# Attention on 64 tokens an image, two images to a tile of 128 partitions, with the class token computed once

## The chip, the cores and the metric

One NeuronCore of a Trainium2 chip (trn2) runs the whole kernel. The metric is device time in microseconds, from a run of the whole program; lower is better.

## The reference

`reference(...)` is one transformer block after a convolution-like tokenizer. The tokenizer makes, from 64 state-space systems, `h` of 64 images x 64 tokens x 512. A class token, the same 512 numbers for every image, is set before the 64 tokens, so an image has 65 rows. Then

```python
h = h + attn(layernorm(h), Wq, bq, Wk, bk, Wv, bv, Wo, bo)   # 16 heads of 32, causal mask
h = h + ffn(layernorm(h), ...)                               # 8 experts, top 2, low-rank parts
```

The mask is causal and the class token is row 0: it attends to itself alone, so its output is its own value row times `Wo`, and it is the same in all 64 images. Every other row attends to the class token and to the tokens up to itself.

## The kernel before

The program is three phases one after the other, each in its own block in which SyncE (which starts all DMAs), GpSimd, ScalarE, VectorE and TensorE have a written order of their own and meet by semaphores: `tokenizer_phase` (writes `tokens` to HBM, with the class row of every image by one DMA), `attention_phase` (reads `tokens`, writes `mixed`) and `expert_phase`. The change is in the second.

`attention_phase` works on quads of four images, `T` = 260 columns (4 x 65). For a quad, normalized rows `normed` (65 partitions an image) are turned on TensorE into columns ("xt", L850, four 65x65 transposes for each of four blocks of 128 features) and split into two float16 parts: `x_hi` by ScalarE (L696) and `x_lo` by VectorE (L743). A product is then three float16 passes (hi*hi, hi*lo, lo*hi) over four feature blocks, 12 matmuls for each of four output blocks (`unit`, L868): units "q", "k", "v" and, from the contexts, "wo", 48 matmuls each. Weights of the model are the stationary operand and 260 columns of `x` the moving one, so values and outputs come out as columns and have to be turned back into rows: "vt" (L874) and "ot" (L880), four 128-column transposes an image. "ct" (L857) turns the contexts.

Attention itself goes image by image (`quad`, loop over `b`). GpSimd writes `k_diag` (L679), the keys of one image spread so that four heads lie side by side in 260 columns. TensorE writes the mask into four PSUM banks (L905, bfloat16), adds the scores (L908, 32-bit float, which the trace counts as two instructions a matmul), VectorE takes maxima (L800) and subtracts them (L802), ScalarE takes the exponential (L722), VectorE sums (L806), TensorE turns the 16 heads' probabilities one by one (L915, 65x65), ScalarE (L725) and VectorE (L808) copy them out, TensorE multiplies them with the values head by head (L926, 16 matmuls of 32 columns), and VectorE scales by the reciprocal sums (L825).

Between these steps TensorE has the units of the neighbouring quads as filler, laid out by hand in `SLOTS`: image `b` of quad `q` has five units between scores and probability turns (`A` part) and three behind them (`B` part), a heavy one (12 matmuls) and a light one (4 transposes) alternately. VectorE adds outputs to `resid` (L750) and SyncE stores four images at a time (L634). LayerNorm statistics (L763 to L777), the power on GpSimd (L670) and the normalization (L784) run two quads ahead. Once a quad a piece of the experts' weights is split in `stage` (ScalarE L730, VectorE L817).

`run_quads` writes out quad 0, then a hardware loop of six turns with two quads each, then the last three quads. The prologue makes the first quad's x, v, k and q; the epilogue turns, multiplies and stores the last one's contexts.

## Time and profile before

| | us |
|---|---|
| median of 3 runs | 3384.27 (3377.47 to 3388.61) |
| profiled execution, its own time | 3373.67 |
| its span | 3371.9 |
| TensorE busy in it | 3213.0 (95%) |
| VectorE, ScalarE, GpSimd busy | 1739.6, 954.0, 198.4 |
| mean granted TensorE clock | 0.975 of 2.4 GHz |

The profile is of one execution. A busy TensorE is not one at its peak: a matmul's time in the profile runs until its last column has left the array, while the next one starts before that. What a matmul costs in a row of them is the distance between their starts. The time of an interval is therefore read from starts, and the engines' busy times say only who else could be in the way.

### The profile page before, as it was taken

The numbers are of one execution on the slowest core, as the hardware profiler recorded it, in microseconds if no ns is written. First come the engines' busy times: TensorE is split into PE (matmuls) and PEld (weight loads), VectorE is DVE, ScalarE is ACT, GpSimd is POOL, SyncE is SP. The second block draws the span as 40 slices with busy tenths as digits, with TensorE's granted clock in tenths as the row PEclk, the third lists the DMA queues.
The fourth block names the chain that finished last, engine by engine and source line by source line (L and its number), as shares of the span: only waits on it lengthen the run. The fifth ranks groups of instructions, "written<-read, shape, count | busy, mean of one in ns | idle before, by whom it ended". The sixth has DMA issues, their size and how long they took to land.

```text
span 3371.9 us, 77353 instructions
## 1 busy us (share of the span) xinstructions
PE 3213.0 (95%) x33780; PEld 3060.6 (91%) x33780; DVE 1739.6 (52%) x3381; ACT 954.0 (28%) x1877; POOL 198.4 (6%) x137
## 2 busy tenths in 40 slices
PE   7999879999999987999999999999999999999999
PEld 6999858888888876999999999999999999999999
DVE  5666447666676754544444444444444444444443
ACT  4455313333333323322222222222222222222222
POOL 1100011111111110000000000000000000000000
PEclk9999979999999987999999999999999999999999
DMA  1221011111111112200000000000000000000000
GB/s 52 57 58 45 17 42 39 52 28 51 52 33 46 46 33 89 65 9 17 12 17 17 7 17 12 17 17 12 11 17 12 17 17 7 17 12 17 17 7 11
DMA packets 52026, 94.33 MB, mean 28 GB/s; under 512 B 11724, under 2 KB 20749, under 8 KB 50669
## 3 DMA queue, kind: packets, MB, share of 16 engines
q1 hardware_dynamic: 51693, 89.02, 9.6%
q8 instruction: 315, 5.16, 0.6%
q14 instruction: 18, 0.15, 0.0%
HBM read 63.58 MB, written 25.56 MB: 26 GB/s over the span
## 4 chain that ended last, share of the span: by engine, by line
PE 58%; DVE 1%; issue 1%; ACT 0%; DMA 0%; SPq 0%; POOL 0%; DVEq 0%; POOLq 0%
PE ps_ffn L1379 19%; PE ps_ffn L1381 19%; PE ps_ffn L1380 19%; DVE f_rest_lo L1225 1%; PE ps_ffn L1488 1%; PE ps_ffn L1438 0%; PE ps_ffn L1478 0%; PE ps_ffn L1451 0%; PE ps_ffn L1450 0%; PE ps_ffn L1449 0%; DVE f_y L1312 0%; ACT f_y_hi L1166 0%; DVE f_gate L1305 0%; DMA f_select<-in_select 0%; DVE f_y_lo L1314 0%
## 5 line engine op out<-in xcount | busy, mean ns | idle before, releaser
L1379 PE MATMUL ps_ffn<-f_x_hi,arena 128*128 128x208 f16 x1600 | 407.6, 255 | 35.9 <-issue 35.4
L1381 PE MATMUL ps_ffn<-f_x_hi,arena 128*128 128x208 f16 x1600 | 407.7, 255 | 0.0
L1380 PE MATMUL ps_ffn<-f_x_lo,arena 128*128 128x208 f16 x1600 | 407.6, 255 | 0.0
L1166 ACT ACTIVATE f_y_hi<-f_y 128x416 f16<-128x416 f32 x280 | 154.0, 550 | 669.8 <-DVE f_y L1312 669.8
L1381 PE MATMUL ps_ffn<-f_am_hi,arena 128*128 128x208 f16 x1280 | 323.8, 253 | 3.4 <-issue 3.2
L1379 PE MATMUL ps_ffn<-f_am_hi,arena 128*128 128x208 f16 x1280 | 324.2, 253 | 0.9 <-DVE f_am_lo L1298 0.9
L1380 PE MATMUL ps_ffn<-f_am_lo,arena 128*128 128x208 f16 x1280 | 324.1, 253 | 0.0
L1312 DVE SCALAR_TENSOR_TENSOR f_y<-ps_ffn,f_gate 128x416 f32<-128x416 f32 x280 | 165.5, 591 | 301.3 <-PE ps_ffn L1381 238.7
L1305 DVE TENSOR_TENSOR f_gate<-f_gate,f_weight 128x416 f32<-128x416 f32 x280 | 164.8, 588 | 268.2 <-ACT f_gate L1163 265.0
L1379 PE MATMUL ps_ffn<-f_sum_hi,f_rest_hi 128*128 128x208 f16 x1120 | 283.1, 253 | 0.0
L1381 PE MATMUL ps_ffn<-f_sum_hi,f_rest_lo 128*128 128x208 f16 x1120 | 282.9, 253 | 0.0
L1380 PE MATMUL ps_ffn<-f_sum_lo,f_rest_hi 128*128 128x208 f16 x1120 | 282.8, 253 | 0.0
L1314 DVE TENSOR_TENSOR f_y_lo<-f_y,f_y_hi 128x416 f16<-128x416 f32 x280 | 165.8, 592 | 172.3 <-ACT f_y_hi L1166 172.3
L1379 PE MATMUL ps_ffn<-f_x_hi,f_rest_hi 128*128 128x208 f16 x960 | 242.5, 253 | 1.1 <-ACT f_gate L1163 1.1
L1381 PE MATMUL ps_ffn<-f_x_hi,f_rest_lo 128*128 128x208 f16 x960 | 242.5, 253 | 0.0
L1379 PE MATMUL ps_ffn<-f_am_hi,f_rest_hi 128*128 128x208 f16 x960 | 242.5, 253 | 0.0
L1380 PE MATMUL ps_ffn<-f_x_lo,f_rest_hi 128*128 128x208 f16 x960 | 242.5, 253 | 0.0
L1380 PE MATMUL ps_ffn<-f_am_lo,f_rest_hi 128*128 128x208 f16 x960 | 242.5, 253 | 0.0
L1381 PE MATMUL ps_ffn<-f_am_hi,f_rest_lo 128*128 128x208 f16 x960 | 242.5, 253 | 0.0
L1163 ACT ACTIVATE f_gate<-ps_ffn 128x416 f32<-128x416 f32 x280 | 143.2, 511 | 336.1 <-PE ps_ffn L1381 333.7
L868 PE MATMUL ps_attn<-b_x_hi,attn_hi 128*128 128x260 f16 x768 | 214.5, 279 | 1.1 <-DVE b_x_lo L743 1.1
L868 PE MATMUL ps_attn<-b_x_hi,attn_lo 128*128 128x260 f16 x768 | 213.0, 277 | 0.0
(233 smaller groups left out, 8069.7 us busy)
## 6 DMA issues: line engine op xcount, KB each, us to landing
f_stage<-in_w_ffn SPq DMA_DIRECT2D x20, 448.0 KB, 4.7
b_rows<-tokens SPq DMA_DIRECT2D x16, 520.0 KB
resid<-tokens SPq DMA_DIRECT2D x16, 520.0 KB
mixed<-resid SPq DMA_DIRECT2D x16, 520.0 KB
f_rows<-mixed SPq DMA_DIRECT2D x20, 416.0 KB
f_resid<-mixed SPq DMA_DIRECT2D x20, 416.0 KB
out<-f_resid SPq DMA_DIRECT2D x20, 416.0 KB
b_stage<-in_w_ffn SPq DMA_DIRECT2D x16, 513.0 KB, 3.8
```

What stands on the lines that cost most here:

```text
L868: last = mm(out[:, 0:T], a[:, m, k, j * P:(j + 1) * P], x[:, k], start=k == 0 and i == 0, stop=k == KT - 1 and i == 2)
L1163: cp(gate[:], bank(2 * par), ACT.Silu, scale=W_UNSCALE).then_inc(S["silu"], 1)
L1166: cp(y_hi[:, par, slot], src, ACT.Copy).then_inc(S["yhi"], 1)
L1225: stt(lo, stage[:, c % STAGES, 0:width], W_SCALE, hi, ALU.mult, ALU.subtract).then_inc(S["wlo"], 1)
L1305: tt(gate[:], gate[:], weight[:, slot].unsqueeze(1).broadcast_to([P, 2, T]), ALU.mult).then_inc(S["scaled"], 1)
L1312: stt(dst, bank(2 * par + 1), W_UNSCALE, gate[:], ALU.mult, ALU.mult).then_inc(S["y"], 1)
L1314: tt(y_lo[:, par, slot], dst, y_hi[:, par, slot], ALU.subtract).then_inc(S["ylo"], 1)
L1379: mm(out_ap, hi, x, start=start, stop=False, skip_group_check=skip)
L1380: mm(out_ap, hi, xl, start=False, stop=False, skip_group_check=skip)
L1381: return mm(out_ap, lo, x, start=False, stop=stop, skip_group_check=skip)
L1488: last = nc.tensor.transpose(ps[0:TR, DOWN + u, k * P:(k + 1) * P], o_t[:, k, u * TR:(u + 1) * TR], eye32[:])
```

## The change

`tokens` holds 64 rows an image, 4096 in all, without class rows. A tile is a pair of images on 128 partitions; a quad is still two pairs, with `T` = 256 columns. Queries, keys and mask are for 64 query rows against 65 keys, the class key in column 0, written into `k_diag` once. The class token's key, value and output row are made once in the prologue; its output is stored to all images by one DMA. `values` and `output` have the rows as stationary operand and 512 columns of weights moving (`row_product`), so nothing is turned back; the value and output biases are folded into one row, `out_bias`, added by GpSimd. Exponentials are written without the class column, which has a small instruction and a product of its own (`cls_prob`, `cls_part`). Heads' probabilities are turned two heads and two images at a time in 128x128 transposes; `v_rows` holds two heads block by block with zeros between, so a context matmul gives two heads of one image. Scores and contexts of the second image go to PSUM partitions 64 to 127. The order on each engine is written out anew. `expert_phase` is unchanged.

```diff
-        QB = 4
-        T = QB * S
+  IMAGES, S, D = mixed.shape
+  KEYS = S - 1
   HEADS, DK = 16, 32
...
   KT = D // P
   G = P // DK
+  PAIRS = IMAGES // 2
+  QUADS = PAIRS // 2
+  T = 2 * P
```

SyncE (`load_rows`, `load_part` and `load_resid` are DMAs behind a wait, as before; `load_rows(n)` waits until set n is normalized; three of them stand before the class store):

```diff
+    sp.dma_start(cls_rows[:], cls_d).then_inc(s_const, 16)
+    for half in range(2):
+      sp.dma_start(rows[:, half], cls_d).then_inc(s_rows, 16)
+    for dst, src in ((eye32, eye32_d), (eye_bf, eye_bf_d), (own_head, own_head_d), (causal, causal_d),
+            (bias, biases), (out_bias, out_bias_d)):
+      sp.dma_start(dst[:], src).then_inc(s_const, 16)
...
+    def store(n, par):
+      sp.wait_ge(s_added, n + 1)
+      for i in range(2):
+        sp.dma_start(mixed[bass.ds(n * 2 + i, 1), 1:S].rearrange("b s d -> (b s) d"),
+              resid[i * KEYS:(i + 1) * KEYS, par]).then_inc(s_stored, 16)
+    def load_resid(n, par):
+      sp.dma_start(resid[:, par], tokens[bass.ds(n * P, P)]).then_inc(s_resid[par], 16)
+    for n in range(3):
+      load_rows(n)
+    sp.wait_ge(s_cls_dve, 1)
+    sp.dma_start(mixed[:, 0], cls_rows[0:IMAGES]).then_inc(s_cls_stored, 16)
+    def quad(q, par, prev, nxt, nxt2, nxt3):
+      if nxt3:
+        load_rows(q + 3)
+      if prev:
+        store(q * 2 - 1, 1)
+        sp.wait_ge(s_stored, q * 64)
+      load_resid(q * 2 + 1, 1)
+      if nxt:
+        load_part(q + 1)
+      store(q * 2, 0)
+      sp.wait_ge(s_stored, q * 64 + 32)
+      if nxt:
+        load_resid(q * 2 + 2, 0)
```

GpSimd, whose prologue takes three roots and writes the class column of `k_diag`:

```diff
+    def key_blocks(par, half):
+      for i in range(2):
+        at = half * P + i * KEYS
+        keys = k_t[:, par, :, at:at + KEYS].unsqueeze(2).broadcast_to([P, KT, G, KEYS])
+        mine = own_head[:].unsqueeze(1).unsqueeze(3).broadcast_to([P, KT, G, KEYS])
+        nc.gpsimd.tensor_tensor(k_diag[:, i, :, :, 1:S], keys, mine, ALU.mult).then_inc(s_diag, 1)
...
+    def quad(q, par, prev, nxt, nxt2, nxt3):
+      for r in range(2):
+        p = q * 2 + r
+        if r == 0 or nxt:
+          pool.wait_ge(s_scores, p + 1)
+          if r:
+            pool.wait_ge(s_qk, q * 4 + 6)
+          key_blocks(1 - par if r else par, 1 - r)
+        pool.wait_ge(s_exp, p + 1)
+        nc.gpsimd.tensor_tensor(cls_part[:], cls_prob[:].unsqueeze(2).broadcast_to([P, HEADS, DK]),
+                    v_cls[:], ALU.mult).then_inc(s_part_cls, 1)
+        pool.wait_ge(s_resid[r], q * 16 + 16)
+        nc.gpsimd.tensor_tensor(resid[:, r], resid[:, r], out_bias[:], ALU.add).then_inc(s_biased, 1)
+        if r and nxt3:
+          root(q + 4)
```

ScalarE (`x_high`, `context_high` and `qk_copy` are copies of a whole bank or of its two halves):

```diff
+    def v_copy(p, par, bank):
+      act.wait_ge(s_vu, p + 1)
+      for i in range(2):
+        src = ps[i * KEYS:(i + 1) * KEYS, bank].rearrange("p (c g d) -> p c g d", g=2, d=DK)
+        for g in range(2):
+          last = cp(v_rows[g * KEYS:(g + 1) * KEYS, par, i, :, g * DK:(g + 1) * DK], src[:, :, g],
+               ACT.Copy, scale=W_UNSCALE)
+      last.then_inc(s_v, 1)
...
+    def quad(q, par, prev, nxt, nxt2, nxt3):
+      for r in range(2):
+        p = q * 2 + r
+        if prev or r:
+          context_high(p - 1)
+        act.wait_ge(s_shift, p + 1)
+        wide = shifted[:].rearrange("p t g k -> p (t g) k")
+        cp(probs[:], wide[:, :, 1:S], ACT.Exp, scale=DK ** -0.5)
+        cp(cls_prob[:], wide[:, :, 0], ACT.Exp, scale=DK ** -0.5).then_inc(s_exp, 1)
+        if nxt:
+          qk_copy(2 * r, q * 4 + 4 + 2 * r, 1 - par, QK)
+        act.wait_ge(s_pt, p + 1)
+        cp(probs_t[:, 0:4], blocks4(SCORES), ACT.Copy).then_inc(s_pt_act, 1)
+        if r == 0 or nxt:
+          v_copy(p + 1, 1 - r, ROWS)
+        if nxt:
+          qk_copy(2 * r + 1, q * 4 + 5 + 2 * r, 1 - par, QK)
+        if nxt2:
+          x_high(p + 5, par, r, ROWS)
+        if r:
           act.wait_ge(s_part, q * 16 + 16)
+          cp(f_hi[:, bass.ds(q * PART, PART)], stage[:], ACT.Copy, scale=W_SCALE).then_inc(s_fhi, 1)
+    run_quads(act, prologue, quad, lambda: context_high(PAIRS - 1))
```

VectorE (`x_low` as `context_low`; `ln_stats` and `ln_rows` are two tiles at a time):

```diff
+    def context_low(p):
+      dve.wait_ge(s_chi, p + 1)
+      tt(c_lo[:], blocks4(TURN), c_hi[:], ALU.subtract).then_inc(s_clo, 1)
+    def add_rows(p, par):
+      dve.wait_ge(s_biased, p + 1)
+      dve.wait_ge(s_wo, p + 1)
+      stt(resid[:, par], ps[:, TURN], W_UNSCALE, resid[:, par], ALU.mult, ALU.add).then_inc(s_added, 1)
+    def quad(q, par, prev, nxt, nxt2, nxt3):
+      for r in range(2):
+        p = q * 2 + r
+        scores = ps[:, SCORES:SCORES + KT, 0:SPAN].rearrange("p t (g k) -> p t g k", g=G)
+        dve.wait_ge(s_scores, p + 1)
         nc.vector.tensor_reduce(top[:], scores, AX.X, ALU.max).then_inc(s_top, 1)
+        dve.wait_ge(s_top, p + 1)
...
+         ALU.subtract).then_inc(s_shift, 1)
+        if prev or r:
+          context_low(p - 1)
+        if r == 0 and nxt2:
+          ln_rows(q + 3)
+        dve.wait_ge(s_exp, p + 1)
         nc.vector.tensor_reduce(sums[:], probs[:], AX.X, ALU.add).then_inc(s_sums, 1)
+        dve.wait_ge(s_pt, p + 1)
+        nc.vector.tensor_copy(probs_t[:, 4:8], blocks4(SCORES + 1)).then_inc(s_pt_dve, 1)
+        dve.wait_ge(s_sums, p * 2 + 1)
+        tt(sums[:], sums[:], cls_prob[:], ALU.add).then_inc(s_sums, 1)
+        dve.wait_ge(s_sums, p * 2 + 2)
+        nc.vector.reciprocal(recip[:], sums[:]).then_inc(s_recip, 1)
+        if r and nxt3:
+          ln_stats(q + 4)
+        dve.wait_ge(s_part_cls, p + 1)
+        dve.wait_ge(s_ctx, p + 1)
+        tt(context[:], ps[:, CTX].rearrange("p (h d) -> p h d", d=DK), cls_part[:],
+         ALU.add).then_inc(s_ctx_sum, 1)
+        dve.wait_ge(s_ctx_sum, p + 1)
+        dve.wait_ge(s_recip, p + 1)
+        tt(context[:], context[:], recip[:].unsqueeze(2).broadcast_to([P, HEADS, DK]),
+         ALU.mult).then_inc(s_norm, 1)
+        if prev or r:
+          add_rows(p - 1, 1 - r)
+        if nxt2:
+          x_low(p + 5, par, r, ROWS)
+        if r:
           dve.wait_ge(s_fhi, q + 1)
+          stt(f_lo[:, bass.ds(q * PART, PART)], stage[:], W_SCALE, f_hi[:, bass.ds(q * PART, PART)],
+            ALU.mult, ALU.subtract).then_inc(s_flo, 1)
```

TensorE (`turn_x` is four 128x128 transposes, `qk(u)` 24 matmuls of 256 columns, `turn_rows` four transposes):

```diff
+    def row_product(bank, hi, lo, m):
+      for k in range(KT):
+        for i, (x, w) in enumerate(((hi, w_hi), (hi, w_lo), (lo, w_hi))):
+          last = mm(ps[:, bank], x[:, k], w[:, m, k], start=k == 0 and i == 0,
+               stop=k == KT - 1 and i == 2)
+      return last
+    def values(par, half, bank):
+      at = slice(half * P, half * P + P)
+      return row_product(bank, x_hi[:, par, :, at], x_lo[:, par, :, at], 2)
...
+    def prologue():
+      pe.wait_ge(s_const, 7 * 16)
+      turn_x(1, 0, ROWS)
+      turn_x(3, 0, 0)
+      turn_x(4, 1, 1)
+      pe.wait_ge(s_xlo, 1)
+      values(1, 0, 2).then_inc(s_vcls, 1)
+      for j in range(KT):
+        for k in range(KT):
+          for i, (w, x) in enumerate(((w_hi, x_hi), (w_hi, x_lo), (w_lo, x_hi))):
+            last = mm(ps[:, 3, j:j + 1], w[:, 1, k, j * P:(j + 1) * P], x[:, 1, k, 0:1],
+                 start=j == 0 and k == 0 and i == 0, stop=j == KT - 1 and k == KT - 1 and i == 2)
+      last.then_inc(s_kcls, 1)
+      pe.wait_ge(s_xlo, 3)
+      for u in range(4):
+        qk(u, 0, 4 + u)
+      values(0, 0, 0).then_inc(s_vu, 1)
+      pe.wait_ge(s_vcls_act, 1)
+      turn_rows(v_cls[:], 1).then_inc(s_cct, 1)
+      pe.wait_ge(s_bvlo, 1)
+      row_product(2, bv_hi, bv_lo, 3).then_inc(s_bo, 1)
+      pe.wait_ge(s_cclo, 1)
+      pe.wait_ge(s_kcls_dve, 1)
+      row_product(3, c_hi, c_lo, 3).then_inc(s_cwo, 1)
+      pe.wait_ge(s_qk, 1)
+      turn_x(5, 0, 4)
+      pe.wait_ge(s_qk, 2)
+      turn_x(6, 1, 5)
+      pe.wait_ge(s_v, 1)
+      pe.wait_ge(s_cls_dve, 1)
+      pe.wait_ge(s_xlo, 5)
...
+    def turn_context(p):
+      pe.wait_ge(s_norm, p + 1)
+      turn_rows(context[:], TURN).then_inc(s_ct, 1)
+    def output(p):
+      pe.wait_ge(s_chi, p + 1)
+      pe.wait_ge(s_clo, p + 1)
+      row_product(TURN, c_hi, c_lo, 3).then_inc(s_wo, 1)
+    def quad(q, par, prev, nxt, nxt2, nxt3):
+      for r in range(2):
+        p = q * 2 + r
+        if prev or r:
+          pe.wait_ge(s_pt_act, p)
+          pe.wait_ge(s_pt_dve, p)
         for t in range(KT):
+          mm(ps[:, SCORES + t, 0:SPAN], eye_bf[:], causal[:], start=True, stop=False)
+        if r == 0:
+          pe.wait_ge(s_qk, q * 4 + 4)
+        pe.wait_ge(s_diag, p * 2 + 2)
         for t in range(KT):
+          for i in range(2):
+            at = slice(i * KEYS, i * KEYS + KEYS)
+            last = mm(ps[at, SCORES + t, 0:SPAN],
+                 q_t[:, par, t, r * P + i * KEYS:r * P + (i + 1) * KEYS],
+                 k_diag[:, i, t].rearrange("p g k -> p (g k)"), start=False, stop=True)
         last.then_inc(s_scores, 1)
+        if prev or r:
+          if prev:
+            pe.wait_ge(s_added, p - 1)
+          turn_context(p - 1)
+        if nxt:
+          pe.wait_ge(s_qk, q * 4 + 4 + 2 * r)
+          if r == 0:
+            pe.wait_ge(s_xlo, p + 5)
+          qk(2 * r, 1 - par, QK)
+        if r == 0 or nxt:
+          if prev or r:
+            if nxt2 or (nxt and r == 0):
+              pe.wait_ge(s_xlo, p + 5)
+            else:
+              pe.wait_ge(s_v, p + 1)
+          values(1 - par if r else par, 1 - r, ROWS).then_inc(s_vu, 1)
+        pe.wait_ge(s_exp, p + 1)
+        for h in range(HP):
+          last = nc.tensor.transpose(ps[:, SCORES + h // 4, h % 4 * P:h % 4 * P + P],
+                       probs[:, 2 * h:2 * h + 2].rearrange("p h k -> p (h k)"), eye32[:])
         last.then_inc(s_pt, 1)
+        if nxt:
+          pe.wait_ge(s_qk, q * 4 + 5 + 2 * r)
+          qk(2 * r + 1, 1 - par, QK)
+        pe.wait_ge(s_pt_act, p + 1)
+        pe.wait_ge(s_pt_dve, p + 1)
+        pe.wait_ge(s_v, p + 1)
+        for h in range(HP):
+          for i in range(2):
+            at = slice(i * KEYS, i * KEYS + KEYS)
+            last = mm(ps[at, CTX, h * 2 * DK:(h + 1) * 2 * DK], probs_t[:, h, at], v_rows[:, r, i, h],
+                 start=True, stop=True)
         last.then_inc(s_ctx, 1)
+        if prev or r:
+          output(p - 1)
+        if nxt2:
+          pe.wait_ge(s_v, p + 2)
+          turn_x(p + 7, r, ROWS)
```

## Rows read from the trace of the kernel before

**Rows 1.** The page: engines over the span, and the clock in 40 slices.
```profile
PE 3213.0 (95%) x33780; PEld 3060.6 (91%) x33780; DVE 1739.6 (52%) x3381; ACT 954.0 (28%) x1877; POOL 198.4 (6%) x137
PEclk9999979999999987999999999999999999999999
```

**Rows 2.** Busy times by stretch: stretch, length, engines, clock, DMA share, GB/s.
```profile
412.00:463.44 51.44, 23.65 (x195) 19.84 (x193) 17.17 (x44) 8.37 (x20) 4.05 (x4) 0.70 0.39 95
463.44:519.25 55.81, 49.38 (x417) 41.02 (x417) 29.71 (x46) 14.12 (x25) 8.73 (x5) 0.82 0.00 1
...
618.00:719.35 101.35, 97.43 (x993) 84.09 (x994) 69.97 (x112) 33.81 (x66) 17.46 (x10) 0.97 0.17 44
...
1121.30:1169.07 47.77, 47.54 (x499) 41.52 (x498) 34.94 (x57) 16.91 (x33) 8.73 (x5) 1.00 0.18 46
...
1218.49:1291.20 72.71, 52.01 (x403) 43.58 (x401) 30.99 (x42) 14.19 (x25) 5.78 (x3) 0.75 0.09 24
```

**Rows 3.** Timeline of TensorE: start, length, line, tile, [idle before]; two images.
```profile
719.35 1.05 PE L905 MATMUL ps_attn<-causal,b_eye_bf 65*65 65x260 bf16 x4 [3.44 <-issue]
720.19 3.67 PE L908 MATMUL ps_attn<-k_diag,q_t 128*65 128x260 f32 x8
...
731.76 0.41 PE L857 MATMUL ps_attn<-b_eye,context 65*128 65x65 f32 x4
732.00 2.03 PE L926 MATMUL ps_attn<-v_rows,probs_t 65*65 65x32 f32 x32
733.87 0.61 PE L905 MATMUL ps_attn<-causal,b_eye_bf 65*65 65x260 bf16 x4
734.32 1.92 PE L908 MATMUL ps_attn<-k_diag,q_t 128*65 128x260 f32 x8
736.07 0.27 PE L868 MATMUL ps_attn<-c_hi,attn_hi 128*128 128x260 f16 x1
...
737.41 0.60 PE L874 MATMUL ps_attn<-b_eye,v_t 128*65 128x128 f32 x4
737.84 0.27 PE L868 MATMUL ps_attn<-c_hi,attn_hi 128*128 128x260 f16 x1
...
740.95 1.11 PE L915 MATMUL ps_attn<-b_eye,probs 65*65 65x65 f32 x16
741.89 0.60 PE L874 MATMUL ps_attn<-b_eye,v_t 128*65 128x128 f32 x4
```

**Rows 4.** Groups by line over the span: the work of the other engines.
```profile
L802 DVE TENSOR_TENSOR probs<-ps_attn,top 65x1040 f32<-65x1040 f32 x64 | 79.1, 1237 | 2.2
L722 ACT ACTIVATE probs<-probs 65x1040 f32<-65x1040 f32 x64 | 67.7, 1058 | 28.0 <-DVE probs L802 28.0
L275 DVE COPY arena<-ps_tok 128x512 f32<-128x512 f32 x80 | 53.2, 686 | 17.1 <-PE ps_tok L441 12.3 <-PE ps_tok L423 3.6
L234 ACT ACTIVATE arena<-ps_tok 128x512 f32<-128x512 f32 x80 | 46.9, 597 | 44.2 <-PE ps_tok L423 25.6 <-PE ps_tok L441 18.6
L679 POOL TENSOR_TENSOR k_diag<-k_t,own_head 128x1040 f32<-128x1040 f32 x64 | 123.7, 1932 | 539.8 <-PE ps_attn L908 531.9 <-ACT k_t L700 7.9
```

**Rows 5.** Timeline at both ends of the attention phase, all engines.
```profile
426.14 0.40 SPq L619 DMA_DIRECT2D b_rows<-tokens  x1
...
431.13 2.47 DVE L763 BATCH_NORM_STATS2 b_stats<-b_rows 65x6 f32<-65x512 f32 x4 [17.35 <-DMA b_rows<-tokens]
...
435.70 1.91 DVE L784 TENSOR_SCALAR b_normed<-b_rows,b_mean,b_rstd 65x512 f32<-65x512 f32 x4 [1.23 <-POOL b_rstd L670]
...
437.64 11.36 SPq L641 DMA_DIRECT2D b_rows<-tokens  x2
...
442.27 2.47 DVE L763 BATCH_NORM_STATS2 b_stats<-b_rows 65x6 f32<-65x512 f32 x4 [1.60 <-DMA b_rows<-tokens]
...
1286.44 0.32 SPq L634 DMA_DIRECT2D mixed<-resid  x1
1291.20 0.32 SPq L1093 DMA_DIRECT2D f_rows<-mixed  x1
```

More of the change, by code:

```diff
@@ new lines, in _, with x_high, qk_copy @@
+                cp = nc.scalar.activation
+                def x_high(x, par, half, bank):
+                    act.wait_ge(s_xt, x + 1)
+                    cp(x_hi[:, par, :, half * P:half * P + P], blocks4(bank), ACT.Copy).then_inc(s_xhi, 1)
+                def qk_copy(u, n, par, bank):
+                    act.wait_ge(s_qku, n + 1)
+                    m, dst = (1, k_t) if u < 2 else (0, q_t)
+                    for a in range(2):
+                        j = u % 2 * 2 + a
+                        last = cp(dst[:, par, j], ps[:, bank, a * T:a * T + T], ACT.Identity,
+                                  bias=bias[:, m, j:j + 1], scale=W_UNSCALE)
+                    last.then_inc(s_qk, 1)
@@ L832, in _, with epilogue @@
+                def epilogue():
+                    context_low(PAIRS - 1)
+                    add_rows(PAIRS - 1, 1)
+                run_quads(dve, prologue, quad, epilogue)
             @block.tensor
@@ L932, in expert_phase, with epilogue @@
+                def epilogue():
+                    pe.wait_ge(s_added, PAIRS - 1)
+                    turn_context(PAIRS - 1)
+                    output(PAIRS - 1)
+                run_quads(pe, prologue, quad, epilogue)
 def expert_phase(nc, weights, ready_pair, consts, mixed, out):
```

528 lines of the change are left out of this document (197 added, 331 removed).

## The prediction

> **What bounds the kernel now.** I read the page first. TensorE is busy 95% of the span and its clock is nearly always granted in full [rows 1]; no other engine is above 52%. So the question is what TensorE has to do in the attention phase, and whether something else comes up when that shrinks.
>
> Then the stretches of the attention phase [rows 2]. From its first DMA at 426.1 to the first DMA of the experts at 1291.2 [rows 5] it takes 865 us: a prologue, quad 0 (55.8), six loop turns of two quads, two plain quads (the first: 47.8, clock 1.00, TensorE busy 47.5), and a last stretch of 72.7 with quad 15 and the epilogue, at a clock of 0.75. One loop turn takes 101.35, which is two plain quads and 5.8 more. The timeline shows what the 5.8 are [rows 3]: 3.44 of idle at the loop's end, and behind it the same eight score instructions in 3.67 instead of 1.92, that is at 1.2 GHz instead of 2.4. There are five such ends inside the loop.
>
> **Prices on TensorE**, from distances of starts [rows 3]. Mask, four instructions of 260 columns: 734.32 - 733.87 = 0.45. Scores, eight: 736.07 - 734.32 = 1.75, or 0.219 each. A projection block of 12 float16 matmuls: 737.41 - 736.07 = 1.34, or 0.1117 each for 260 columns. Four 128-column transposes: 0.43. Sixteen probability turns: 0.94, or 0.059 each, and about 0.18 of waiting ahead of them. Contexts, 32 instructions: 1.87, or 0.058 each. Four 65-column turns: 0.24. A quad is then 4 x 0.45 + 4 x 1.75 + 192 x 0.1117 + 4 x 1.12 + 16 x 0.43/2 (vt and ot, eight groups) + 8 x 0.24 + 4 x 1.87 = 1.8 + 7.0 + 21.4 + 4.5 + 3.4 + 1.9 + 7.5 = 47.5. The plain quad measured 47.8, so the price list can be trusted.
>
> **The same list for the changed quad** (two pairs).
> - Mask: one set a pair instead of one an image, 2 x 0.45 = 0.9 (was 1.8).
> - Scores: 4 banks x 2 images x 2 instructions a pair, the same 260 columns. In a row at 0.219: 32 x 0.219 = 7.0, as now.
> - Queries and keys: 96 matmuls of 256 columns at 0.110 = 10.6 (half of the 192 were 10.7).
> - Values and outputs: 48 matmuls of 512 columns. No row has this shape in this phase; by columns 0.1117 x 512/260 = 0.220, and without the fixed part above 260/2.4 GHz = 0.1083, 0.2167. I take 0.219, since the projection row is nearest: 10.5 (was 10.7). All transposes of values and outputs go: -3.4.
> - Probability turns: 16 of 128 columns at 0.109 and two waits: 1.75 + 0.35 = 2.1 (was 4.5).
> - Contexts: 64 instructions with 64 columns on both sides. The turns (65 and 65 columns) cost 0.059, the present contexts (65 stationary, 32 moving) 0.058, so the moving side is free up to 65: 64 x 0.058 = 3.7 (was 7.5).
> - Turns of x and contexts: 4 x 0.43 = 1.7 (was 1.9).
>
> Sum 36.5, against 47.5 by the same list. The gain of 11 comes from contexts 3.8, values' and outputs' turns 3.4, probability turns 2.4, mask 0.9 and small ones.
>
> **Who could be in the way.** From the end of the scores the softmax chain is maximum and subtraction, 1.24 each, and exponential, 1.06 and a small one of about 0.2, with hand-overs some 4.0 in all [rows 4]; TensorE has the context turn, `qk` of 2.6 and `values` of 2.6 in between, 5.7. So the chain is covered, by 1.7. The copies of the turned probabilities (0.69 on VectorE, behind a sum of 1.24 that runs during the turns) lie under a `qk` of 2.6. The context of pair p-1 (two VectorE operations of 0.69) has output, turn, mask and scores as cover, 7. VectorE per pair: three wide ones of 1.24, six of 512 columns at 0.69, statistics and normalization of one tile 1.4 and small ones 0.7 (priced as the 512-column row), half a weight piece 0.6 (1026 columns as a wide one): 10.5 of 18.2. Its rows have 65 and 128 partitions at one price (1237 for 1040 columns, 686 for 512 on 128), so fuller tiles cost nothing. ScalarE: exponential 1.3, nine copies of at most 0.60, half a weight piece 0.5: 7. GpSimd: two key blocks of 1.93, and two of 512 columns at about 1.0 by its own row's rate, half a root 0.5: 6.4.
>
> **The queues.** On SyncE `load_rows` leads each quad and waits for the normalization in the first half of it; behind it stand a store, a load and a weight piece that waits for VectorE's last operation of the quad, and behind that the next store and residual load. That load is wanted by GpSimd for the bias, and GpSimd's next key blocks are queued behind it. A late load can thus delay scores. From output added to residual loaded is a store of about 4.8 from the last store to the next phase [rows 5] and a load taken as long: 9.6 at most, and 1.9 more where the weight piece stands between. GpSimd reaches the bias some 8 after the addition, so it may stand still for up to 4; its next key blocks are wanted only some 12 later. I cost it at nothing; were that cover gone, each microsecond late would be one a pair.
>
> **Both ends.** Before, first rows are issued at 426.1 and used at 431.1, the second set at 442.3, quad 0 begins at 463.4 [rows 2, 5]. After, the class rows are first. Their normalization ends at about 437.0 and only then the first tokens are issued; landing like the second set in 4.6, statistics, root and normalization 4.3, turn, split 3: `qk` begins at about 449.5. Behind it 96 matmuls (10.6), values, class turn, bias row and class output (3 x 2.6 + 0.4), two turns and splits (2.5) and some idle: quad 0 at about 477, +13.5. Quad 0 has neither an output nor a context turn for its first pair but exposed chains: 34.5 for 55.8, where the present one has no filler from the quad before and a clock of 0.82. Last stretch: pair 30 takes 14.6 with its chain bare by 1.2, pair 31 has no filler at all (chain 4.1, turns, copies and contexts at 1.2 GHz, output), then the last turn, split, output, addition and store, 46.5 for 72.7.
>
> **Sum.** Quad 0 at 477.0, loop at 511.5, twelve quads of 36.5 and five ends of 5.8 to 978.5, two quads (36.5 and 35.6) to 1050.6, last stretch to 1097.1, against 1291.2: -194. On the profiled execution's own time, 3373.7 - 194 = 3179.6. The median of the runs shown lies 10.6 above that execution, so the forecast for a median is **3190**, -5.7%.
>
> **Rivals.**
> - **Side by side** (faster than forecast). Scores and contexts of the two images write different partitions of PSUM and use different halves of the array's columns. No row has such a pair, so 0.219 is bounded by 0.219 and half of it. If the second image's instruction streams beside the first's, scores cost 3.5 less a quad, 56 in all; whether contexts gain is open, as their price seems to be the weight load; at most 30. Time 3134, or 3104 with both. The cover stays: a pair would be 16.4 and the chain sits behind the scores.
> - **Gaps between modes** (a little slower than forecast, still faster than before). A 260-column matmul is 0.27 long while the next starts 0.11 later, so 0.16 is in flight. If the array empties at each of four changes between full and half width, 128 x 0.16 = 20: 3210.
> - **Two bare waits a pair** (slower than before). TensorE waits at the exponentials and at the probability copies. If both covers failed by a gap like the loop's, with the fall to 1.2 GHz behind it, each costs 5.8: 64 x 5.8 - 29 = +342, 3532. It decides from 6.1 a pair lost (194/32), that is from both gaps; one gives 3347. For: first quad before, where such waits stood open and the clock was 0.82. Against: the covers above.
> - **A late residual** as in the queues: with 2 a pair, 3254.
>
> The Trainium skill's TensorEngine Tiling (Array Packing), Key Properties, says that different tiles can load weights and multiply in parallel, and also that a change of tiling mode drains the engine; by the first rule the sum would be the first rival's 3134 or less, by the second the 3210, and no row of this trace has a half-width pair to agree or disagree with either.
>
> **Chances.** Forecast 0.45, side by side 0.39, mode gaps 0.08, late residual 0.05, two bare waits 0.03. The range goes from 3104 less 10 for scatter to 3210 and a little: 3094 to 3216. A measurement here can tell 0.3%, 10 us. Faster 0.96, same 0.01, slower 0.03.
>
> **What would show it.** Pair period 18.2 at clock 1.00 between loop ends; scores with starts 0.219 apart (rival: two within a few ns); context starts 0.058 apart; row products 0.219; no idle before the probability turns; GpSimd's key blocks long done before the scores. The forecast is wrong if VectorE or GpSimd appears as what the scores or turns wait for, or if the clock drops outside loop ends.

## The result, and the profile after

The changed kernel takes **3056.02 us** (median of 4 runs, 3053.01 to 3058.45) against 3381.76 of the kernel before (4 runs, 3377.47 to 3388.61): ratio 0.9035, 95% interval 0.9016 to 0.9053, 326 us less. The forecast was 3190 us with a range down to 3094: the direction is right, the size is not. The profiled execution took 3058.45 us, span 3056.6, so it can be set against the sum's 3179.6: 121.2 less than forecast. The other 13 us between 3190 and 3056 are the step from that execution to the median: the forecast added 10.6, and here the median lies 2.4 below the profiled execution.

The windows of the changed kernel, cut as [rows 2] are: prologue, quad 0, one loop turn of two quads, the two plain quads behind the loop, the last stretch.

```profile
429.26:473.35 44.09, 27.45 (x216) 19.23 (x217) 16.04 (x45) 9.57 (x20) 8.07 (x9) 0.78 0.28 85
473.35:502.03 28.68, 28.68 (x265) 20.74 (x266) 19.98 (x39) 10.68 (x24) 13.77 (x10) 1.00 0.09 29
612.98:676.39 63.41, 63.41 (x563) 44.70 (x560) 42.22 (x69) 25.64 (x54) 26.38 (x18) 1.00 0.23 66
882.45:914.15 31.70, 31.70 (x282) 22.37 (x280) 19.19 (x26) 12.82 (x27) 12.53 (x8) 1.00 0.18 51
914.15:944.98 30.83, 30.83 (x274) 21.42 (x272) 16.47 (x22) 13.16 (x27) 12.35 (x8) 1.00 0.18 52
944.98:983.29 38.31, 26.24 (x181) 13.95 (x179) 19.64 (x25) 7.68 (x14) 8.35 (x6) 0.84 0.21 55
```

A loop turn is 63.41 for 101.35, TensorE busy in all of it and the clock at 1.00: two plain quads of 31.70 and nothing more. TensorE issues 563 matmuls in it for 993. The attention phase ends at 983.29, where it ended at 1291.20: 307.9 us earlier. The experts' phase behind it, which the change does not touch, took 2073.3 for 2080.7.

The timeline of TensorE in one pair of the loop, to be read beside [rows 3] (equal instructions in a row are one line; "x16 in 1.98" is the last one's end less the first one's start):

```profile
703.97 1.15 PE L1029 MATMUL ps_attn<-v_rows,probs_t 128*64 128x64 f32 x32
705.05 0.39 PE L926 MATMUL ps_attn<-attn_hi,c_hi 128*128 128x512 f16 x1
...
707.65 0.60 PE L908 MATMUL ps_attn<-b_eye,b_normed 128*128 128x128 f32 x4
708.09 0.61 PE L988 MATMUL ps_attn<-causal,b_eye_bf 128*128 128x260 bf16 x4
708.63 1.98 PE L995 MATMUL ps_attn<-k_diag,q_t 128*64 128x260 f32 x16
710.53 0.66 PE L937 MATMUL ps_attn<-b_eye,context 128*128 128x128 f32 x4
711.02 0.27 PE L918 MATMUL ps_attn<-b_x_hi,attn_hi 128*128 128x256 f16 x1
...
713.64 0.38 PE L926 MATMUL ps_attn<-attn_hi,b_x_hi 128*128 128x512 f16 x1
...
716.23 1.04 PE L1017 MATMUL ps_attn<-b_eye,probs 128*128 128x128 f32 x8
717.11 0.27 PE L918 MATMUL ps_attn<-b_x_hi,attn_hi 128*128 128x256 f16 x1
...
719.82 1.15 PE L1029 MATMUL ps_attn<-v_rows,probs_t 128*64 128x64 f32 x32
```

From one L1029 to the next is 15.85, with no wait in brackets anywhere. The sixteen half-width scores of 260 columns (a score matmul is two instructions in the trace, so the halves take turns two by two) need 1.90 from start to the next line's start, where the forecast had 16 x 0.219 = 3.5; eight of them took 1.75 before. The 32 contexts take 1.08 for 1.87. Everything else is at its price: twelve row products 2.60 (0.217 each), 24 for queries and keys 2.62, eight probability turns 0.88, and the turns of new rows 0.44. The mask ahead of the scores took 0.54 for 0.45 and the context turn behind them 0.49 for 0.43.

What TensorE waits for (us in all, times, longest), and two groups of the other engines that came out otherwise than forecast (groups by line from 450 to 985 us):

```profile
PE ps_ffn L1493 <- issue: 36.7, 17, 2.4
PE ps_attn L908 <- DVE b_normed L814: 28.6, 2, 22.2
...
PE ps_attn L1017 <- ACT cls_prob L769: 3.9, 2, 3.2
```

```profile
L814 DVE TENSOR_SCALAR b_normed<-b_rows,b_mean,b_rstd 128x512 f32<-128x512 f32 x30 | 31.7, 1095 | 0.8 <-POOL b_rstd L670 0.8
L706 POOL TENSOR_TENSOR resid<-resid,b_out_bias 128x512 f32<-128x512 f32 x32 | 40.9, 1278 | 40.9 <-DMA resid<-tokens 40.9
```

The probability turns waited for exponentials only twice, at 951 and 963 us in the last stretch (0.65 and 3.24 us). The residual does arrive late, 40.9 us over the phase (2.5 to 2.8 us in the first pair of nearly every quad, once 4.4), and TensorE waits for nothing of GpSimd behind it. The pause that stood at each end of the attention loop is not in the list at all; the same kind of pause is still there in the experts' loop, 36.7 us in 17 pieces.

### The profile page after: what moved, and what is told of

The parts are those of the page before. It is cut to its first block, busy times and chain, and to the rows that moved or that the text cites. A ratio compares the mean times of both kernels' runs of the same rounds, so it can differ in the third digit from the quotient of the medians.

```text
span 3056.6 us, 70203 instructions
## 1 busy us (share of the span) xinstructions
PE 2934.3 (96%) x30416; PEld 2736.9 (90%) x30416; DVE 1524.9 (50%) x3047; ACT 889.6 (29%) x1785; POOL 271.8 (9%) x205
## 4 chain that ended last, share of the span: by engine, by line
PE 64%; DVE 2%; issue 1%; ACT 0%; DMA 0%; SPq 0%; POOL 0%; DVEq 0%; POOLq 0%
PE ps_ffn L1493 21%; PE ps_ffn L1494 20%; PE ps_ffn L1495 20%; DVE f_rest_lo L1339 1%; PE ps_ffn L1602 1%; PE ps_ffn L1552 0%; PE ps_ffn L1592 0%; PE ps_ffn L1564 0%; PE ps_ffn L1565 0%; PE ps_ffn L1563 0%; DVE f_y L1426 0%; ACT f_y_hi L1280 0%; DVE f_gate L1419 0%; DVE f_y_lo L1428 0%; DMA f_select<-in_select 0%
## 5 line engine op out<-in xcount | busy, mean ns | idle before, releaser
L1493 PE MATMUL ps_ffn<-f_x_hi,arena 128*128 128x208 f16 x1600 | 406.0, 254 | 37.2 <-issue 36.7
L1493 PEld LDWEIGHTS ps_ffn<-f_x_hi,arena 128*128 128x128 f16 x1600 | 157.7, 99 | 41.8 <-issue 40.8
L1495 PE MATMUL ps_ffn<-f_y_hi,arena 128*128 128x208 f16 x640 | 161.7, 253 | 0.0
```

Source lines behind the costliest of these rows:

```text
L1493: mm(out_ap, hi, x, start=start, stop=False, skip_group_check=skip)
L1495: return mm(out_ap, lo, x, start=False, stop=stop, skip_group_check=skip)
```

## The experiments

Times are medians; each ratio is to the kernel before, run beside it on the same chip (3379.5 to 3383.4 us, so times of different rows compare to about 0.1%). "Pair" is the distance of one pair's mask instructions to the next one's.

| run | time, us | ratio, 95% interval | pair, us |
|---|---|---|---|
| the change | 3056.0 | 0.9035, 0.9016 to 0.9053 | 15.85 |
| 1 scores by image | 3082.1 | 0.9115, 0.9100 to 0.9130 | 16.78 |
| 2 scores and contexts by image | 3105.6 | 0.9189, 0.9174 to 0.9205 | 17.53 |
| 3 four quads a turn | 3063.0 | 0.9061, 0.9045 to 0.9076 | 15.85, two ends longer |
| 4 contexts last | 3068.8 | 0.9080, 0.9065 to 0.9095 | 15.85 and 17.03 in turn |
| 5 before, attention unrolled | 3344.8 | 0.9890, 0.9873 to 0.9906 | - |
| 6 four quads, contexts last | 3086.2 | 0.9135, 0.9120 to 0.9150 | as 4, two ends longer |
| 7 experts unrolled | 3013.4 | 0.8917, 0.8903 to 0.8932 | 15.85 |
| 8 contexts last, halves moved | 3056.9 | 0.9039, 0.9024 to 0.9054 | 15.85 |
| 9 images apart | 3142.6 | 0.9285, 0.9259 to 0.9311 | 18.60 |
| 10 before, both unrolled | 3300.3 | 0.9759, 0.9732 to 0.9787 | - |
| 11 after, both unrolled | 3011.0 | 0.8898, 0.8875 to 0.8922 | 15.85 |
| 12 turns between scores | 3079.2 | 0.9116, 0.9103 to 0.9128 | 16.76 |

### Do the two images' matmuls run side by side? (runs 1, 2, 9)

Run 1 only swaps the two loops around the scores, so that the same sixteen instructions come image by image:

```diff
-for t in range(KT):
-    for i in range(2):
+for i in range(2):
+    for t in range(KT):
```

> Edit: in the changed kernel the 16 score instructions of a pair are issued by image (all four banks of image 0, then of image 1) instead of alternating; the work is the same. Theory (two half-width matmuls stream side by side only when neighbours in the queue lie in different halves of the array): scores go from 1.90 back to 16 x 0.219 = 3.5 a pair, pair 15.85 -> 17.4, 32 pairs +51 us, about 3107. Rival (a half-width 32-bit matmul is cheaper by itself, whatever stands beside it): scores stay 1.90, time 3056.

Run 2 swaps those of the contexts too (h and i):

> Edit: as s1, and the 32 context instructions of a pair by image too. Side by side: contexts from 1.08 back to 32 x 0.058 = 1.86 a pair, 32 pairs +25 on top of s1, about 3132, which is the forecast's price list. Rival (each cheaper by itself): 3056. If contexts were quick because of their small size and not their place, s2 equals s1.

Run 9 adds the turn of the previous context between the first image's scores and the second's:

```diff
 for i in range(2):
     for t in range(KT):
         ... scores of image i, bank t
+    if i == 0 and (prev or r):
+        turn_context(p - 1)
```

> The changed kernel with scores and contexts by image, as in the run before with both, and with the turn of the previous pair's context put between the first image's eight scores and the second's, so that no score of one half has one of the other half next to it. Theory (a 64-column matmul shares the array's time only with one of the other half that stands within a few instructions of it): the 16 scores now take 16 x 0.219 = 3.5 us instead of 2.83, a pair 17.53 + 0.67 = 18.2 us, which is what the forecast had for a pair, and the time is 3105.6 + 31 x 0.67 = 3126 us (3122 to 3132, the wait for the scores starting 0.6 us later at most). Rival (the 2.83 came from something else than the border between the halves): pair stays at 17.5, 3106 us.

Timelines of TensorE: run 1's scores, run 2's contexts, run 9's scores.

```profile
601.89 2.90 PE L995 MATMUL ps_attn<-k_diag,q_t 128*64 128x260 f32 x16
604.72 0.66 PE L937 MATMUL ps_attn<-b_eye,context 128*128 128x128 f32 x4
```

```profile
604.32 1.90 PE L1029 MATMUL ps_attn<-v_rows,probs_t 128*64 128x64 f32 x32
606.15 0.39 PE L926 MATMUL ps_attn<-attn_hi,c_hi 128*128 128x512 f16 x1
```

```profile
563.94 1.97 PE L995 MATMUL ps_attn<-k_diag,q_t 128*64 128x260 f32 x8
565.84 0.66 PE L937 MATMUL ps_attn<-b_eye,context 128*128 128x128 f32 x4
566.42 1.97 PE L995 MATMUL ps_attn<-k_diag,q_t 128*64 128x260 f32 x8
568.32 0.28 PE L918 MATMUL ps_attn<-b_x_hi,attn_hi 128*128 128x256 f16 x1
```

And what had started 0.2 us after the first score, in the changed kernel (window 708.65 to 708.85) and in run 9 (563.95 to 564.15):

```profile
708.63 0.44 PE L995 MATMUL ps_attn<-k_diag,q_t 128*64 128x260 f32 x2
563.94 0.43 PE L995 MATMUL ps_attn<-k_diag,q_t 128*64 128x260 f32 x1
```

The same instructions on the same data, only in another order: sixteen scores take 1.90, 2.83 or twice 1.90, and 32 contexts 1.08 or 1.83. In run 9 eight of one half take as long as sixteen of both in turn. In the changed kernel single scores start in twos, 7 ns apart, and in run 9 one by one, 0.219 apart. So matmuls on opposite halves of the array's columns share its time when they stand close together, for long matmuls and for short ones.

Runs 1 and 2 were expected at 3107 and 3132 and took 3082 and 3106: their halves were not wholly apart. In run 1 the single starts fall into two series 0.219 apart, and the second begins at 602.825 beside the first one's fifth, three instructions before the first ends. Four of each image's eight thus run side by side at the border, so that sixteen take twelve places. Run 9 takes that away for the scores. Its time was 16 above what was expected: the pair came to 18.60, not 18.2. That is run 2's 17.53, 0.97 more for the scores (twice 1.90 for 2.83) and 0.10 more for the turn between them. In its contexts about three at the border are still shared, as in run 2. Going to full width and back once more has a price of its own, which run 12 measures.

### What does a change of width cost? (run 12)

The four full-width turns of the previous context, one behind each bank's scores instead of four behind all:

```diff
 for t in range(KT):
     for i in range(2):
         ... score of image i, bank t
+    if prev or r:
+        transpose(ps[:, TURN, t * P:t * P + P], context[:, t * P:t * P + P])
-if prev or r:
-    turn_context(p - 1)
```

> The changed kernel with the four full-width turns of the previous pair's context set one behind each bank's two scores, instead of behind all eight pairs of scores; nothing is added or taken away, and each bank's two halves stay side by side (0.217 for the two, twice). TensorE goes from full to half width and back four times for the scores instead of once. Theory (the array empties at a change of width): from the trace of the changed kernel a change into the scores costs 0.54 - 4 x 0.109 = 0.10, one out of them 1.90 - 8 x 0.217 = 0.16, so three more of each cost 0.78 a pair: 15.85 becomes 16.6, and 31 pairs give 24 us, 3080 us (3074 to 3086), ratio 0.911. Rival (the 0.16 is the time of a last score whose halves don't stream quite together, paid once a bank or never, and changes are free): nothing, 3056 to 3058. The wait for the exponentials does not come up in either: the scores end 1.5 + 0.8 us later at most against the work behind them, of which 1.9 is slack, so at most 0.4 a pair of wait ahead of the probability turns.

The timeline of TensorE in run 12, one pair's scores:

```profile
698.86 0.66 PE L995 MATMUL ps_attn<-k_diag,q_t 128*64 128x260 f32 x4
699.45 0.33 PE L1005 MATMUL ps_attn<-b_eye,context 128*128 128x128 f32 x1
699.71 0.66 PE L995 MATMUL ps_attn<-k_diag,q_t 128*64 128x260 f32 x4
700.30 0.33 PE L1005 MATMUL ps_attn<-b_eye,context 128*128 128x128 f32 x1
700.56 0.66 PE L995 MATMUL ps_attn<-k_diag,q_t 128*64 128x260 f32 x4
```

One bank's four scores and one turn take 0.85. Their work is 2 x 0.217 + 0.109 = 0.54, so going out (0.16) and in again (0.15) is 0.31; three more of them make the pair 0.91 longer, from 15.85 to 16.76. The expectation had 0.78 a pair and 24 us. The attention phase is 27.1 us longer (572.3 for 545.1), as 0.91 a pair makes it; the time rose by only 23.2 since the phases ahead of it and behind it, which the edit does not touch, were 8.8 shorter in the two profiled executions. So the forecast's faster rival and its slower one both hold at once: the halves run side by side, and each change of width has its price.

### Where did the loop's pause go? (runs 3 to 7, 10, 11)

Run 3 puts four quads in a turn of the loop, three turns for six:

```diff
-with eng.Fori(0, (QUADS - 4) // 2) as i:
-    quad(i * 2 + 1, ...); quad(i * 2 + 2, ...)
+with eng.Fori(0, (QUADS - 4) // 4) as i:
+    quad(i * 4 + 1, ...); quad(i * 4 + 2, ...); quad(i * 4 + 3, ...); quad(i * 4 + 4, ...)
```

> Edit: the attention loop of the changed kernel runs three turns of four quads instead of six of two; the order of all work is the same. Theory A (the 3.4 us gap of the kernel before came from the size of the loop's body, about 990 matmuls a turn there and 560 here): with about 1120 a turn the gap comes back at two loop ends, 3.4 idle and a fall of the clock, 5.8 each, about 3068, and the timeline shows idle put down to issue at both. Theory B (the gap is hidden by the long row products now ahead of the loop's end): no gap, 3056.

Run 4 puts the previous pair's output and the turns of new rows ahead of the contexts, so that a turn ends with 1.08 us of short matmuls instead of 2.6 us of long ones and four turns:

```diff
+if prev or r:
+    output(p - 1)
+if nxt2:
+    turn_x(p + 7, r, ROWS)
 for h in range(HP):
     ... contexts
-if prev or r:
-    output(p - 1)
-if nxt2:
-    turn_x(p + 7, r, ROWS)
```

> Edit: in the changed kernel the output product and the turn of x of each pair stand ahead of the context matmuls, which are then the last of a loop turn (32 short instructions, 1.08 us, in place of 3.0 us of long ones). Theory B (cover by long instructions): a gap of some 2 us or more at each of five loop ends, with the clock behind it 2 to 6 each, 3066 to 3085. Theory A (size of the body): no gap, 3056 to 3060.

Run 6 has both edits:

> The changed kernel with both edits of the two runs before: four quads a turn of the attention loop (two loop ends instead of five), and the previous pair's output and the turns of new columns put ahead of the contexts, so that the last thing TensorE has in hand at a loop end is 32 short matmuls rather than long ones. By the size of the body alone the ends lose what they lost with four quads a turn, 0.6 to 0.8 us each: 3068.8 + 1.4 = 3070 us. By the length of the tail in hand alone (no matter the body) nothing is lost, as with contexts last: 3069. If both count (the fetch takes as long as the body makes it, less the work in hand), each of the two ends loses 2 to 3.5 us and the clock falls behind it for 2 to 4 us more: 3074 to 3082, with the pause ahead of the first transpose or weight column of the next turn, released by nothing that the profile shows.

Run 5 writes the attention loop of the kernel before out (`for i in range(...)` for `with eng.Fori(...)`), run 7 the experts' loop of the changed kernel, run 10 both loops of the kernel before, run 11 both of the changed one.

> The kernel before, with its attention loop (six turns of two quads) written out, so that no engine's program jumps back there; nothing else differs, and the experts' loop stays. Theory: the pause of 3.4 us at each of the five loop ends, and the clock that fell behind it, is the price of the jump back itself (the new instructions reach TensorE late). Then the five ends lose about 5.8 us each: 29 us less, 3351 us, ratio 0.991, and every quad takes 47.5 to 47.8. Rival: the pause was a wait of the work itself (probabilities, keys or columns late in every second quad) which the releases do not name; then it stays at the same quads, 3380 us. A second rival, that a program written out costs its own late instructions, would show as short pauses spread over all quads and a time above 3380.

> The changed kernel with the experts' loop (18 turns) written out; the attention part as in the changed kernel. In the changed kernel TensorE stands still at each of the 17 jumps back of that loop, 36.7 us in all ahead of the first matmul of a block, released by nothing that the profile shows. Theory (a jump back makes the next instructions late): these go, 36 us less, about 3020 us, ratio 0.893 to the kernel before. Rival (the pause is a wait for the block's activations or its weights, only not named): the time stays at 3056. Rival from the other side (a long program without jumps has to be read in all through the queues, beside the weights): pauses within the blocks, and no gain or a loss.

> The kernel before with both loops of TensorE's long phases written out, attention (as in the run that gave 3344.8) and experts (which gave 43 us on the changed kernel). Theory (a pause belongs to a jump back, so the two add up): 3344.8 - 43 = 3302 us, ratio 0.977. Set beside the changed kernel with its experts' loop written out (3013.4) the change itself, freed of what the loops cost, is then worth 289 us instead of 325. Rival: the longer program is late elsewhere, time above 3310.

> The changed kernel with both loops written out. Its attention loop showed no pause at its jumps back (563 matmuls a turn), so writing that one out should give nothing over the experts' alone: 3013 us, within 3. If each jump there costs something which the long matmuls in hand hide only in the trace's reading, or moves waits of the other engines, 3 to 10 us less.

Timelines of TensorE at the first loop end of run 3 and at both loop ends of run 6 (lines two further down):

```profile
627.64 0.60 PE L910 MATMUL ps_attn<-b_eye,b_normed 128*128 128x128 f32 x4
628.78 0.60 PE L990 MATMUL ps_attn<-causal,b_eye_bf 128*128 128x260 bf16 x4 [0.55 <-issue]
```

```profile
636.30 0.80 PE L990 MATMUL ps_attn<-causal,b_eye_bf 128*128 128x260 bf16 x4 [3.11 <-issue]
637.04 3.41 PE L997 MATMUL ps_attn<-k_diag,q_t 128*64 128x260 f32 x16
...
771.63 0.60 PE L990 MATMUL ps_attn<-causal,b_eye_bf 128*128 128x260 bf16 x4 [3.28 <-issue]
772.16 2.85 PE L997 MATMUL ps_attn<-k_diag,q_t 128*64 128x260 f32 x16
774.94 1.12 PE L939 MATMUL ps_attn<-b_eye,context 128*128 128x128 f32 x4
```

With 563 matmuls a turn there is no pause, whether the turn ends in long work (the change) or in short (run 4). With twice as many there is one, 0.55 and 0.79 behind long work, 3.11 and 3.28 behind short. Behind both pauses of run 6 the scores also run at the lower clock (sixteen in 3.41 and 2.85 where they took 1.98; the granted clock is 0.89 in the 16 us around each end), behind the short pauses of run 3 they don't (clock 1.00). The kernel before, with 993 matmuls a turn and contexts last, had 3.44 [rows 3]. So the pause needs a long body, and what TensorE still has in hand then covers part of it. The change lost the pause by shortening the body. Which length counts, TensorE's matmuls, all its instructions or another engine's part of the body, no run separates, since all grew together.

That it belongs to the jump back is shown by runs 5 and 7: with the jump gone the pause is gone. The kernel before, unrolled, goes through its twelve loop quads like this (before's own twelve below):

```profile
524.74:1099.40 574.66, 571.88 (x5956) 498.38 (x5954) 419.37 (x673) 202.92 (x396) 104.79 (x60) 0.99 0.17 46
```

```profile
519.25:1121.30 602.05, 582.18 (x5955) 503.49 (x5954) 419.63 (x673) 202.87 (x396) 104.79 (x60) 0.97 0.17 44
```

The same 5955 matmuls in 27.4 us less: five ends of 5.5. (The two profiled executions differ by 27.6 in all, the medians by 35. Beside the loop, run 5's experts' phase, untouched, took 10.4 less; its quad 0 took 3.5 and its last stretch 6.5 more, both at a lower granted clock, 0.77 for 0.82 and 0.69 for 0.75. What moved that clock no run shows.) Run 7 lost all 17 pauses of the experts' loop, and 43 us for 36.7 of idle (its mean granted clock is 0.987 for 0.984); run 10 gave what both unrollings add up to (3302 expected, 3300.3 measured), and run 11 no more than run 7: 3011.0 and 3013.4, a difference inside their intervals. A jump back without a pause costs nothing that can be seen: the twelve loop quads took 380.4 us in the change and in run 11 alike.

Runs 3 and 6 did not take the times expected. Run 3 was expected at 3068, with 3.4 of pause at each end, and took 3063. Run 6 took 3086, above the 3074 to 3082 expected from pauses. Its attention phase ends 6.6 us later than run 4's, which the two ends explain; its experts' phase is 9.5 longer (2079.4 for 2069.9), with the same matmuls. Run 3 has the same there (2080.0 for 2073.3 in the change), while its attention loop is only 1.7 longer. So most of what run 3 lost stands in a phase that it does not touch. The experts' loop is where this phase varies: with the loop kept it took 2069.0 to 2080.7 in the eleven traces of this case that keep it, with the loop written out 2030.0 to 2030.5 in all three. TensorE's waits put to issue in it are 24 pieces in runs 3 and 6 for 17 in the change, but only about 1 us more in sum. Why its jumps cost more in some programs is open.

### Why was every second pair late in run 4? (run 8)

Run 4's loop ends had no pause, yet it took 13 us more than the change, a time that the theory of pauses had expected (3066 to 3085) and the theory of the body's size had not (3056 to 3060). The timeline says otherwise: every second pair took 17.03, with TensorE waiting for the exponentials (18.0 us over the phase for 3.9, 0.96 in such a pair). Run 4's timelines of VectorE and of GpSimd in such a pair:

```profile
504.36 0.68 DVE L793 TENSOR_TENSOR b_x_lo<-ps_attn,b_x_hi 128x512 f16<-128x512 f32 x1
504.95 2.87 DVE L891 SCALAR_TENSOR_TENSOR arena<-b_stage,arena 128x1026 f16<-128x1026 f32 x1
507.75 1.23 DVE L859 TENSOR_REDUCE top<-ps_attn 128x16 f32<-128x1040 f32 x1
```

```profile
504.85 4.73 POOL L677 TENSOR_TENSOR k_diag<-k_t,own_head 128x1024 f32<-128x1024 f32 x2 [5.38 <-PE ps_attn L995]
```

VectorE's piece of the experts' weights takes 2.87 beside GpSimd's key blocks, where it took 1.23 in the changed kernel, and the two key blocks 4.73, where they take 3.75 undisturbed; the maximum of the scores stands behind it. Without the 1.64 us that the piece took longer, the wait of 0.96 would be gone (an estimate from these rows). Run 8 keeps run 4's order on TensorE and moves only the two halves of the weight piece:

```diff
 ScalarE, second pair of a quad:
+    f_hi[...] = stage * W_SCALE        (behind the exponentials, was last)
 VectorE, second pair of a quad:
+    f_lo[...] = stage * W_SCALE - f_hi (behind 1 / sums, was behind the new columns' split)
```

> The changed kernel with contexts last (3068.8 us, every second pair 17.03 instead of 15.85), and in it the two halves of the experts' weight piece moved: ScalarE's ahead of the copy of the query and key rows, VectorE's behind the row statistics' reciprocal instead of behind the normalization. Theory: the second pair was late since VectorE's weight piece took 2.87 us beside GpSimd's key blocks instead of 1.22. Away from the key blocks it takes about 1.2 again, the probabilities' top value comes 1.2 us earlier, every pair takes 15.85 and the time is that of the changed kernel, 3054 to 3058 us. Rival (the order on ScalarE or VectorE decides, not how the two hold each other up): the piece, wherever it stands, keeps the exponentials as late as before or makes the copies later: 3068 or more, every second pair still 17 us.

Timelines of VectorE and of GpSimd in the same pair of run 8:

```profile
505.40 1.23 DVE L859 TENSOR_REDUCE top<-ps_attn 128x16 f32<-128x1040 f32 x1
506.66 1.24 DVE L861 TENSOR_TENSOR shifted<-ps_attn,top 128x1040 f32<-128x1040 f32 x1
507.82 0.68 DVE L847 TENSOR_TENSOR c_lo<-ps_attn,c_hi 128x512 f16<-128x512 f32 x1
508.42 2.10 DVE L814 TENSOR_SCALAR b_normed<-b_rows,b_mean,b_rstd 128x512 f32<-128x512 f32 x2
```

```profile
505.30 3.75 POOL L677 TENSOR_TENSOR k_diag<-k_t,own_head 128x1024 f32<-128x1024 f32 x2 [4.25 <-PE ps_attn L995]
509.19 1.05 POOL L703 TENSOR_TENSOR cls_part<-cls_prob,v_cls 128x512 f32<-128x512 f32 x1
```

Now the maximum and the subtraction, which read the scores from PSUM, stand beside the key blocks, and neither side is slower for it (1.23, 1.24, 3.75). The weight piece is back at 1.23, every pair at 15.85, the time at 3056.9. Two normalizations beside GpSimd's work take 2.10, as in the changed kernel (2.13); in run 4, where they stood while GpSimd was idle, one took 0.54.

Not every operation that works in SBUF alone pays. The sum of the exponentials, a reduction of 1024 columns of SBUF, stands beside GpSimd's class part in one pair of the changed kernel, and GpSimd is idle beside it in the next:

```profile
682.71 1.22 DVE L868 TENSOR_REDUCE sums<-probs 128x16 f32<-128x1024 f32 x1 [0.65 <-ACT cls_prob L769]
682.78 1.05 POOL L703 TENSOR_TENSOR cls_part<-cls_prob,v_cls 128x512 f32<-128x512 f32 x1
...
700.39 1.21 DVE L868 TENSOR_REDUCE sums<-probs 128x16 f32<-128x1024 f32 x1
```

So beside GpSimd VectorE's weight piece and normalization pay, its reduction and its operations from PSUM do not, and it matters only if the chain of maximum and exponential stands behind the one that pays. What sets the first two apart from the reduction no run tests.

## Why the prediction was right in part and wrong in its size

The sum of the miss on the profiled execution, from the windows above against the steps as forecast:

| step | forecast | measured | difference |
|---|---|---|---|
| quad 0 starts | 477.0 | 473.35 | -3.7 |
| quad 0 | 34.5 | 28.68 | -5.8 |
| twelve loop quads | 12 x 36.5 | 12 x 31.70 | -57.6 |
| five loop ends | 29.0 | 0 | -29.0 |
| two plain quads | 72.1 | 62.53 | -9.6 |
| last stretch | 46.5 | 38.31 | -8.2 |
| experts' phase | as before | 2073.3 for 2080.7 | -7.4 |

That is 121.3, the whole of it. The experts' part of it is scatter of a loop that the change leaves alone: with that loop written out the phase took 2030.0 before the change (run 10) and 2030.4 after it (run 11).

**The step that failed** is "Scores: ... In a row at 0.219: 32 x 0.219 = 7.0, as now", and with it the contexts' 64 x 0.058. I had the other case as the first rival, at 0.39, and took the row that was nearest, though no row showed two half-width matmuls next to each other. The runs show halves side by side for both: 3.5 becomes 1.74 and 1.86 becomes 0.93 a pair, 2.7 less. Changes of width give back 0.5 of it (0.10 into the scores, 0.16 out of them, 0.09 and 0.15 around the contexts). 18.25 - 2.7 + 0.5 = 16.05; the last 0.2 is the hand-over ahead of the probability turns, which was priced at 0.18 a pair and did not occur, and 0.003 a row product. That price was misread: before the change the turns start 0.11 to 0.22 behind the last projection matmul, and 0.11 of this is that matmul's own price, already counted. The rival as written gave 56 and "at most 30", 86 in all: that is what the halves gave, before the changes of width. Run 9, in which no score is shared and few contexts are, has a pair of 18.60, the forecast's 18.25 and 0.35 for the widths.

**The second step that failed** was never argued: "five such ends" were carried over at 5.8 each. I read the pause as something that a loop has, and did not ask what it depended on, though the change halves the body's instructions. What the runs showed in its place: no pause at 563 matmuls a turn (the change, run 4), and the pause back when the body is doubled (runs 3 and 6). Worth 29 us, and no rival held it. Without it the range would have reached to 3065.

**Right:** the list itself. Row products were bounded at 0.2167 to 0.220 and came at 0.217; queries and keys at 0.109; contexts' moving side free up to 64; transposes of values and outputs gone. The cover of the softmax chain was forecast at 1.7: in the last full pair, TensorE's turns start at 937.71 with no wait, and the only waits are where no other pair's work was left. VectorE and GpSimd never bound inside the loop. The late residual was forecast to leave GpSimd idle up to 4 at a time and to cost nothing; it was idle 40.9 in all, once for 4.4, and cost nothing. **Two bare waits** did not come; nor did a fall of the clock between the loop's first turn and its last.

**Right by luck:** VectorE's normalization was priced like the 512-column row, 0.69; it took 1.10 on average beside GpSimd. That cost nothing here, since the chain's maximum stood ahead of it. Run 4 shows how near it was: the same kind of slowdown one place earlier cost 1.18 in every second pair.

The Trainium skill, TensorEngine Tiling (Array Packing), Key Properties, has both rules, that tiles can load weights and multiply in parallel and that a change of tiling mode drains the engine. Runs 1, 2 and 9 agree with the first (1.90 against twice 1.90 for the same scores), run 12 with the second (0.31 for out and in). The mistake was to weigh them against each other as rivals, when they add.

## What to carry to other kernels

- Half-width matmuls cost half only if one of the other half stands within a few instructions (32-bit ones were measured here): make the tile the innermost loop, and count the changes between half and full width, since each pair of changes cost 0.31 us here. Keep half-width work in few long groups.
- Before a pause at a loop's end is carried over into a forecast, ask how many instructions the new body has and what is in hand at its end. Where such a pause is still there, write the loop out: it gave 43 us in the experts' loop. The fastest kernel of this study is the change with both loops written out (3011.0 us, 45 less than the change alone); the experts' loop alone gives 3013.4. Free of both loops' pauses the change is worth 3300.3 - 3011.0 = 289 us, not 326.
- When VectorE and GpSimd work at the same time, let VectorE's operations from PSUM stand beside GpSimd's large ones, and put no step of the critical chain behind one that pays there, as the normalization and the weight piece did.

## What the runs showed of the hardware that was not expected

- Two half-width 32-bit matmuls on opposite column halves run fully side by side: 8 x 0.217 us for sixteen of 260 columns, and 16 x 0.058 for 32 of 64 columns, although 0.058 is more than those columns take at 2.4 GHz (0.027). At the border of two groups, each on one half, four of 260 columns still ran beside four of the other half, the later group starting before the earlier had started its last three (run 1).
- Going from half to full width costs 0.15 to 0.16 us, back again 0.09 to 0.15.
- The pause at a loop's jump back: none at 563 matmuls a turn, 3.1 to 3.5 us at 993 and 1126 with little in hand, 0.55 to 0.79 at 1126 with 2.6 us and more in hand, about 2.2 in the experts' loop (36.7 us in 17, some 1130 matmuls a turn).
- VectorE and GpSimd hold each other up in some of the work that VectorE does on SBUF alone: the weight piece took 2.87 for 1.23 on 1026 columns, the normalization 1.05 for 0.54 on 512, and GpSimd's two blocks 4.73 for 3.75. The reduction of 1024 columns took 1.22 for 1.21, and operations that read PSUM their 1.23 either way.
